# First attention of a two-layer Flamingo block: the loop over batches written out, and the first two contexts loaded by the stage before

**Trace summary.** How to read it: one execution, slowest core, us unless ns; L and a number is a source line. 1 busy time by engine, 2 the same in 40 slices (tenths; PEclk the granted TensorE clock), 3 DMA queues, 4 the chain that set the end, 5 groups by cost and what they waited for, 6 DMA issues and landing times. The chain is left out here.

```text
span 3109.8 us, 68711 instructions
## 1 busy us (share of the span) xinstructions
PE 2589.3 (83%) x19758; PEld 1312.1 (42%) x19758; DVE 2228.3 (72%) x8194; ACT 2086.2 (67%) x3430; POOL 1253.6 (40%) x1598
## 2 busy tenths in 40 slices
PE   7958888888888888658786699999999999999278
PEld 5725555555555555435321133332333333333245
DVE  8638777777777787447456899898988889991322
ACT  5749878888888888525221188787877878889022
POOL 1427767777777777523002422222222223000432
PEclk9968889888888888889787599999999999999589
DMA  7720000000000000181531133233323333210221
GB/s 230 257 65 11 13 14 12 12 12 12 22 12 14 12 12 12 38 268 31 85 85 48 54 85 93 86 93 93 84 85 90 88 101 98 71 46 2 90 72 45
DMA packets 159444, 205.97 MB, mean 66 GB/s; under 512 B 74511, under 2 KB 127053, under 8 KB 159081
## 3 DMA queue, kind: packets, MB, share of 16 engines
q1 hardware_dynamic: 148732, 161.85, 19.2%
q0 software_dynamic: 10352, 39.92, 3.7%
HBM read 135.21 MB, written 66.62 MB: 65 GB/s over the span
## 5 line engine op out<-in xcount | busy, mean ns | idle before, releaser
L2143 ACT ACTIVATE pb<-sps 128x512 f32<-128x512 f32 (+1 forms) x1664 | 894.0, 596 | 281.1 <-PE sps L2085 266.9
L2166 DVE TENSOR_REDUCE mx<-wps 128x2 f32<-128x802 f32 x1024 | 954.1, 989 | 94.9 <-PE wps L2058 79.5
L1076 DVE MAX8 cand<-sc 128x8 f32<-128x46 f32 (+1 forms) x4480 | 603.2, 199 | 181.3 <-issue 112.3
L852 PE MATMUL scores<-ctxT,qT 97*128 97x512 f32 (+1 forms) x1024 | 486.2, 629 | 94.5 <-ACT sc L964 81.5
L2100 PE MATMUL ops<-pb,va 128*9 128x256 f32 x6656 | 529.1, 389 | 9.4 <-ACT ot L2149 8.4
L852 PEld LDWEIGHTS scores<-ctxT,qT 97*128 97x128 f32 x1024 | 224.9, 229 | 370.8 <-issue 271.1
L1942 POOL COPY va<-XX 128x128 f32<-128x128 f32 (+1 forms) x208 | 50.2, 299 | 705.7 <-PE ops L2100 697.9
L735 POOL TENSOR_TENSOR prf<-sc,prf 128x1601 f32<-128x1601 f32 x64 | 229.7, 3589 | 150.2 <-ACT prf L971 149.0
L2058 PE MATMUL wps<-FO,Y 56*128 56x401 bf16 x1024 | 196.8, 369 | 49.1 <-DVE mx L2166 34.0
L735 POOL TENSOR_TENSOR prs<-sc,prs 128x1601 f32<-128x1601 f32 x64 | 230.4, 3600 | 10.1 <-ACT prs L971 5.0
L827 PE MATMUL misc<-diag,prs 128*128 128x128 f32 (+1 forms) x1664 | 229.1, 292 | 5.5 <-issue 4.5
(11 more groups left out here) (411 smaller groups left out, 4073.7 us busy)
## 6 DMA issues: line engine op xcount, KB each, us to landing
FO<-keys SPq DMA_DIRECT2D x392, 50.0 KB
XX<-keys SPq DMA_DIRECT2D x392, 50.0 KB
keys<-kpb POOLq DMA_DIRECT2D x42, 400.2 KB, 3.5
toep<-kernpad SPq DMA_DIRECT2D x8, 2048.0 KB, 15.1
values<-s_vs SPq DMA_DIRECT2D x16, 832.0 KB, 6.0
XX<-values SPq DMA_DIRECT2D x16, 832.0 KB, 4.5
keysf<-s_kf SPq DMA_DIRECT2D x16, 800.5 KB, 3.9
Y<-queries SPq DMA_DIRECT2D x784, 8.0 KB
```

The lines of the kernel that those rows point to most:

```text
L852: ins = t.matmul(scores[:, c:c + n], q, ctxT[par][0:C + 1, c:c + n], start=True, stop=True)
L1076: st.add(v.max(cand[s % 2][:, 8 + n:8 + n + 7 * NP + 1:NP], sc[s % 4][:, c:c + w]))
L2143: nc.scalar.activation(pb[(UNITS * g + u) % 8][0:rows_, :, :], sps[(UNITS * g + u) % SB][0:rows_, :, :], ACT.Exp).then_inc(p_ready, 1)
L2166: v.tensor_reduce(mx4[:, q, h:h + 2, c], both, AX.X, ALU.max).then_inc(work_read, 1)
```

**Starting point.**

| what | value |
|---|---|
| median of 3 runs | 3096.38 us (3095.9 to 3113.73) |
| profiled execution | 3111.27 us, span 3109.8 us |
| granted TensorE clock, mean over the span | 0.873 |
| PE, DVE, ACT, POOL busy over the span | 83%, 72%, 67%, 40% |
| first selection instruction of the first attention | 200.49 us |
| last slot of the first attention begins (MAX8 cand<-cand) | 1274.19 us |

**Computes.**

```python
# x_text (16, 256, 128), x_vision = ctx_768 (16, 1601, 96), H = 4, DH = 32, K_TOP = 32
Q = (x_text @ Wq).reshape(Bb, Tt, H, DH)
K = (x_vision @ Wk).reshape(Bb, Gg, H, DH)
scores = jnp.einsum('bthd,bghd->bhtg', Q, K) / np.sqrt(DH).astype(np.float32)
scores = jnp.where(vision_mask[:, None, None, :], scores, -jnp.inf)
topv, topi = jax.lax.top_k(scores, K_TOP)
probs = jax.nn.softmax(topv, axis=-1)
attn = jnp.zeros_like(scores).at[bi, hi, ti, topi].set(probs)
attn_mean = attn.mean(axis=1)
V = x_vision @ Wv
c_t = jnp.einsum('btg,bgd->btd', attn_mean, V)
c_t = c_t * text_mask[..., None]
scale_in, shift_in = jnp.split(c_t @ W_film_in + b_film_in, 2, axis=-1)
scale_out, shift_out = jnp.split(c_t @ W_film_out + b_film_out, 2, axis=-1)
```

**Patch.** The first attention's loop of seven rounds becomes a Python loop over the 16 batches, on all engines that walk it (SyncE, GpSimd, TensorE, ScalarE, VectorE), so that batch numbers and wait values are constants. The context buffers `ctxn` and `ctxT` are now allocated once and shared by the two stages. Setup's last two steps load contexts 0 and 1 again, and setup waits for them before it ends; the first attention loads only the two mask rows at its start. The counts that TensorE waits for change accordingly.

```diff
-        ctxn = [sb(f"s_ctxn{i}", [P, KT, C]) for i in range(2)]
-        ctxT = [sb(f"s_ctxT{i}", [C + 1, NK]) for i in range(2)]
+        ctxn, ctxT = k.ctxn, k.ctxT
...
             for b in range(B):
-                if b + 2 < B:
-                    sp.wait_ge(kv_ready, kv_number["c", b, 3] + 1)
-                    load(b + 2)
+                sp.wait_ge(kv_ready, kv_number["c", b, 3] + 1)
+
+                load((b + 2) % B)
...
             for i in range(2):
+                sp.wait_ge(ctx_in[i], 32 * (B // 2 + 1))
                 sp.wait_ge(kf_saved[i], 16 * B // 2)
                 sp.wait_ge(vs_saved[i], 16 * B // 2)
...
         def walk(eng, step):
 
 
-            step(0, 0, 1, True, False)
-            with eng.Fori(0, (B - 2) // 2) as i:
-                step(2 * i + 1, 1, i + 2, False, False)
-                step(2 * i + 2, 0, i + 2, False, False)
-            step(B - 1, 1, None, False, True)
+            for b in range(B):
+                step(b, b % 2, (b + 1) // 2 + 1, b == 0, b == B - 1)
 
         @block.sync
         def _(sp):
+            def load_mask(b, par):
+                sp.dma_start(ctxT[par][C:C + 1, :], k.maskrow[bass.ds(b, 1), :]).then_inc(ctx_in[par], 16)
+
...
-                sp.dma_start(ctxT[par][C:C + 1, :], k.maskrow[bass.ds(b, 1), :]).then_inc(ctx_in[par], 16)
+                load_mask(b, par)
 
             def step(b, par, visit, first, last):
-                if not last:
-                    load(b + 1, 1 - par, None if first else number(b, "u1'") + 1)
-
-            sp.wait_ge(ready, 1)
-            load(0, 0, None)
+                if not (first or last):
+                    load(b + 1, 1 - par, number(b, "u1'") + 1)
+
+
+            for b in range(2):
+                load_mask(b, b)
             walk(sp, step)
...
                 if g == 0:
-                    pe.wait_ge(ctx_in[par], 48 * visit)
+                    pe.wait_ge(ctx_in[par], 48 * visit - 32)
...
                     k.tmask = sbf("tmask", [P, T])
+                    k.ctxn = [sbf(f"ctxn{i}", [P, KT, C]) for i in range(2)]
+                    k.ctxT = [sbf(f"ctxT{i}", [C + 1, NK]) for i in range(2)]
```

More of the change, by code:

```diff
@@ L568, in sem @@
             return k.used[-1]
-        ctxn = [sb(f"ctxn{i}", [P, KT, C]) for i in range(2)]
-        ctxT = [sb(f"ctxT{i}", [C + 1, NK]) for i in range(2)]
+        ctxn, ctxT = k.ctxn, k.ctxT
         xn = [sb(f"xn{i}", [P, QT, D]) for i in range(2)]
```

**Predicted.** No engine was taken as full in the first attention; a ring of hand-overs between engines set its pace. Savings of 4.5 + 24 + 12 = 40 us took 3096 to 3056 us, expected between 3022 and 3088 us.

**Outcome.** The kernel now needs 1.5% less time.

The kernel after took 3053.53 us (median of 4 runs, 3045.99 to 3060.87), the kernel before 3096.14 us (4 runs): a ratio of 0.985, with a 95% interval of 0.9806 to 0.9893. That is 42.6 us less, against the 40 us that were forecast (3056 us, 3022 to 3088). The two profiled executions have spans of 3109.8 and 3059.2 us, 50.6 us apart. All of that lies ahead of the first attention's last slot, which begins at 1274.19 us before and at 1223.5 us after, 50.7 us earlier; what follows takes the same (1835.6 and 1835.7 us). Of the 50.7 us, 4.1 stand before ScalarE's first score copy, 5.0 in batches 0 and 1, 37.9 in batches 2 to 14 and 3.7 in batch 15.

The account below looks back on a forecast made before the run.

Parts of the forecast that it names:

- 4.5 us at the stage's start: First attention's start: PE would no longer wait for the context and mask after GpSimd's last memset; about 4.5 us saved.
- seven jumps back of VectorE: First attention's loop edge: DVE idle 3.40 us, read as the jump back; seven edges, 24 us saved.
- 12 us for other differences between a batch with the jump and one without: First attention's loop: other 3.6 us a round, partly the edge's knock-on, partly PE's clock; half of 25 us counted, 12.
- nothing for register arithmetic: First attention's waits: their register arithmetic mostly runs ahead of the busy engines, so removing it was counted as nothing.
- The way to the other side: First attention's 16 straight batches: instruction-fetch stalls as often as the loop's, 3.67 us a batch, 59 us, ending at 3115 us.

Follow-up runs that it names:

- the fully written-out kernel: The kernel after, but batches 1 to 14 in one round of a loop on all engines, values reduced to constants by the build: 3048.78 us, ratio 0.9872.

**Why the prediction was right, and where its account was wrong.**

The forecast was 3056 us, from three terms: 4.5 us at the stage's start, 24 us for seven jumps back of VectorE, 12 us for other differences between a batch with the jump and one without, and nothing for register arithmetic. Measured were 3053.53 us, 42.6 us less than before. Start and jump were read rightly in kind. The number came out partly by luck: the jumps were counted one too many, and the 12 us had no such source.

**The main cause is that VectorE jumps back six times, and each time waits for instructions.** Put back on VectorE alone, the loop took 3073.69 us, 22 us above the fully written-out kernel on the same chip by their ratios (0.9943 and 0.9872, give or take 20 us), and 24 us above it over the 13 batches from 2 to 14 of the two traces. There a batch with the jump takes 68.24 us and its neighbour 64.83, 3.4 us more. That it is the fetch is shown by the trace of the kernel before and by a run. In the trace a packet of an instruction queue starts 1.0 us after VectorE's branch at each of the six jumps, and the first instruction at the target comes 1.8 to 2.0 us after the packet's start. The first jump takes 3.2 us from the branch at 400.8 us to the next work at 404.02. The run was made by keeping the loop and all its arithmetic on all engines and only announcing the closing branch: 3070.49 us (ratio 0.9915, 0.9879 to 0.995) against 3092.43 us (1.001, 0.9978 to 1.0041) for the plain loop, with VectorE idle 1.07 us after the jump instead of 3.4, and batches with the jump no longer than the others (66.0 and 66.1 us). There no packet of an instruction queue starts between VectorE's branch and the target, 0.6 us later. The traces also show what a jump back costs by its length. Over a round of two batches VectorE's took 3.0 us to the first instruction at the target, with 926 instructions of a round in the trace, and GpSimd's and ScalarE's 0.3 us, with 244 and 272. Over a round of six batches, with 724 and 812, these two took 2.6 and 2.5 us as well.

**The jumps were counted as seven and are six.** A loop of seven rounds falls out of its last one: VectorE's idle times after the closing branch were 3.2 to 3.4 us six times and 0.40 us the seventh. In the profiled execution of the kernel before, the six batches with the jump took 69.75 us and the seven others 66.57, so the term is 6 x 3.2 = 19 us and not 24.

**The start came out as read.** PE now starts at 181.24 us instead of 185.79, 4.55 us earlier, released by GpSimd's last memset, which stands where it stood. By itself this is too small for the timed runs: with the loop put back everywhere and only the early loads left, the ratio was 1.001 (0.9978 to 1.0041).

**The 12 us for knock-on and clock rested on a misreading.** I had two neighbouring batches of 64.8 and 71.8 us, took 3.4 of the 7.0 us between them for the jump and half of the other 3.6 us as going with it. But these lengths were taken between rows of VectorE that stand behind its wait for ScalarE's copy of the counter, and that wait was 5.0, 2.1 and 4.9 us at the three rows. I had put these idle times down to the counter's read and jump, which are only 1.2 to 1.5 us of each. By ScalarE's first score copies the two batches took 66.68 and 69.96 us: 3.3 us apart, the jump and nothing else. What the sum lacked instead is that every batch became shorter apart from the jump: the 13 batches took 66.57 us without their jumps and take 65.12 us now, 1.45 us less each or 19 us in all. By the measured times, 42.6 - 4.5 - 19 = 19 us are left for it too, where the forecast had 12.

**The step that failed for these 19 us is, at least in part, the register arithmetic, counted as nothing because it "mostly runs ahead of the busy engines".** It does on VectorE, whose looped batches without the jump take the same 64.8 to 65.0 us as constant ones, and the loop on TensorE alone took 3044.59 us, no more than the written-out kernel. On GpSimd it doesn't: with the loop there alone the kernel took 3061.85 us, 17 us more than with it on TensorE alone, give or take 13. It isn't GpSimd's jump: at each one GpSimd's queue was at the target 0.3 us after the branch, and GpSimd's work went on without a gap. What the trace shows directly is the FiLM store, which GpSimd sends 0.67 us after its last sum when the address comes from a register and 0.30 us after when it is constant; once a batch GpSimd's next subtraction and cut follow without idle time, and the next score copy comes 0.3 to 0.4 us later. That is 0.37 us a batch, 5 us in 14 batches, if all of it is passed on. The four kernels in which GpSimd's values come from registers and VectorE doesn't jump, jumps once or has its jump announced had ratios of 0.9902 to 0.9928; the three with constants on GpSimd and VectorE 0.985 to 0.9873.

How the 19 us divide stays open. The costs don't add up over the batches: with the loop on GpSimd alone, six batches took 64.8 us in spite of the later store, and six others 65.9 to 66.7. With the plain loop on all engines the batches without the jump took 64.7 us on the mean in one execution, as if written out; in the execution of the kernel before, 66.57 with the same loop. With two rounds of six batches on all engines, hence one jump, the kernel took 3064.84 us, and even its two written-out batches behind the loop took 66.8 and 65.9 us. Most batches without a jump took about 64.8 us or about 66.6 us, in written-out and in looped code, and no run separates what the register values do beyond the 0.37 us from what decides between the two. ScalarE's and SyncE's loops weren't run alone.

**The way to the other side didn't happen.** It was that straight code stalls at fetching as often as the loop, by 3.67 us a batch. Written out, the instruction queues moved 4.70 MB instead of 4.21, and DVE's idle time at "issue" fell from 112.3 to 70.7 us instead of rising. The one stall of 3.3 to 3.9 us in each of the later batches stayed; of 3.86 us, 2.3 were the wait for ScalarE's copy.

TensorE's clock goes with all this: over 13 batches its granted mean rose from 0.84 to 0.89 and PE's busy time fell from 758.53 to 708.99 us for the same 3628 matmuls. In two neighbouring batches of the kernel with VectorE's loop it was 0.89 without and 0.87 with the jump. No run holds the clock fixed, so how much of the gain passes through it stays open.

**What to carry to other kernels.**

Where engines hand over to each other in a ring and none is full, look for the one that jumps back over a long round with none of its work still running. Here that was VectorE: 926 instructions a round in the trace, its last work ended at 400.62 us, the branch at 400.8, 3.0 us to the target. Such an engine's idle time at "issue" after the loop's closing branch, times the rounds less one, was most of what its loop cost (6 x 3.2 of 24 us). Compare a batch with the jump to its neighbour between rows that have no varying wait just in front. "Issue" alone doesn't mean that an engine waits for its instructions: look whether its queue waits for a semaphore there, as VectorE's did for 2.3 of 3.86 us. Try the loop with its closing branch announced before writing it out; here that was worth 22 us by the medians, of some 42. And look at register arithmetic engine by engine: no cost was seen on VectorE and TensorE, but one of 0.37 us a batch on GpSimd, which sends the FiLM store from a computed address between two hand-overs.

**What the runs showed of the hardware.**

- The same jump kept VectorE's queue for 3.0 us from its branch to the first instruction at the target (400.8 to 403.8 us), and GpSimd's for 0.3 us (400.5 to 400.8). GpSimd lost nothing by it: its instruction of 0.62 us, begun before the branch, ran until 401.02 us, where the next began. On ScalarE it was 0.3 us (396.6 to 396.9), and TensorE's branch took 0.2 us.

```profile
L666 POOLq COMPARE_BRANCH  x1: 59/59/59, 400.5 to 400.5; - x1
L666 POOLq FUSED_REGOPS  x1: 83/83/83, 400.8 to 400.8; - x1
```

- It went by the length of the round on GpSimd, ScalarE and TensorE. These are rounds of two batches; in a round of six batches the same step took GpSimd 2.6 us (658.1 to 660.7), ScalarE 2.5 us, VectorE 3.0 us, and TensorE's branch took 3.4 us. Announcing the branch brought VectorE's, over two batches, down to 0.6 us (787.0 to 787.6).

- The long jumps go with a packet of an instruction queue between branch and target, which starts 1.0 us after VectorE's branch (six of six in the kernel before) and, in the round of six batches, 1.0 us after GpSimd's and 0.9 after ScalarE's. In the 0.3 us jumps of GpSimd and ScalarE at 400.5 and 396.6 us, and in all six of VectorE's with the branch announced, there is none.

- The kernel's executions spread with its rhythm: those of the kernel before lay between 3071.8 and 3115.16 us on one chip (25 runs), and its profiled rounds of two batches were about 136.6 us in one execution and 133.1 us in another with the same loop. Written out, 10 of the 13 batches from 2 to 14 took 64.7 to 65.1 us. Behind the first attention's last slot, where no kernel here differs from another, the ten profiled executions took 1817.0 to 1836.3 us. The one profiled pair, 50.6 us apart, is 8 us off the 42.6 of the medians.
